# Graph network, three layers: how many tiles of a ring round are fetched row by row

## The diff under test

Only slot 14 keeps a tile that comes by single rows: SyncE fetches 96 of them in chunks of 32, ScalarE 32, four behind each of the first eight relus of a round. The last tile of slot 13 is gathered by GpSimd. Both engines use one semaphore, `fetched`, and the table of row addresses has one row in place of two.

```diff
-SYNC_GROUP, SHARED_GROUP = 14, 13
-SHARED_BY_SYNC = 48
-CHUNK = 16
-ACT_ROWS = 8
+ROW_GROUP = 14
+BY_SYNC = 96
+SYNC_CHUNK = 32
+ACT_ROWS = 4
...
-                def fetch_rows(b, u, group, count, fetched):
-                    for first in range(0, count, CHUNK):
+                def fetch_rows(b):
+                    freed = l * NG + ROW_GROUP + 1 + S0 - RING
+                    if not isinstance(b, int):
+                        wait_apart(sp, agg_done, b * RING + freed)
+                    elif b or l:
+                        sp.wait_ge(agg_done, b * RING + freed)
+                    for first in range(0, BY_SYNC, SYNC_CHUNK):
...
-                    freed(SHARED_GROUP)
-                    fetch_rows(b, 1, SHARED_GROUP, SHARED_BY_SYNC, shared_fetched)
-                    freed(SYNC_GROUP)
-                    fetch_rows(b, 0, SYNC_GROUP, EP, sync_fetched)
...
-                    if slot in (SYNC_GROUP, SHARED_GROUP):
+                    if slot == ROW_GROUP:
                         tiles = TG - 1
...
-                        act.load(at, row_at[1:2, bass.ds(b * EP + first, ACT_ROWS)])
+                        act.load(at, row_at[0:1, bass.ds(b * EP + first, ACT_ROWS)])
...
-                        if k < (EP - SHARED_BY_SYNC) // ACT_ROWS:
-                            fetch_rows(b, SHARED_BY_SYNC + k * ACT_ROWS)
+                        if k < (EP - BY_SYNC) // ACT_ROWS:
+                            fetch_rows(b, BY_SYNC + k * ACT_ROWS)
...
-                        by_rows = {SYNC_GROUP: sync_fetched, SHARED_GROUP: shared_fetched}
-                        if k in by_rows:
+                        if k == ROW_GROUP:
                             wait_apart(dve, e_done, first_group + (k + 1 + S0))
-                            take(dve, by_rows[k], 16 * EP)
+                            take(dve, fetched, 16 * EP)
```

More of the change, by code:

```diff
@@ L57, in gnn_kernel @@
     assert ND * UT + LAST == -(-nodes // P) and NB == -(-NG // HB) and NGP <= P * GR and NI <= NBU
-    assert REST == RING and EP % CHUNK == 0 and SHARED_BY_SYNC % CHUNK == 0
-    assert (EP - SHARED_BY_SYNC) % ACT_ROWS == 0 and (EP - SHARED_BY_SYNC) // ACT_ROWS < SHARED_GROUP < SYNC_GROUP < RING - 1
+    assert REST == RING and BY_SYNC % SYNC_CHUNK == 0
+    assert (EP - BY_SYNC) % ACT_ROWS == 0 and (EP - BY_SYNC) // ACT_ROWS < ROW_GROUP < RING - 1
     h_table = [nc.dram_tensor(f"h_table{u}", (NR * P, D), f32).ap() for u in range(2)]
@@ L84, in gnn_kernel @@
         far_attr = sb("far_attr", [KA, EP])
-        row_at = sb("row_at", [2, (NFULL + 1) * EP], i32)
+        row_at = sb("row_at", [1, (NFULL + 1) * EP], i32)
         onehot = sb("onehot", [P, NHOT, TG, WIN])
@@ L202, in gnn_kernel @@
         row_at_in = sem("row_at_in")
-        sync_fetched = sem("sync_fetched")
-        shared_fetched = sem("shared_fetched")
+        fetched = sem("fetched")
         e_done = sem("e_done")
@@ L306, in _ @@
                     sp.dma_start(idx[0:EP, :], src_t).then_inc(idx_in, 16)
[L307 to L310, removed]
+                    of_group = src_g.rearrange("(b t) e -> b t e", t=RING * TG)[:, ROW_GROUP * TG + TG - 1, :]
+                    sp.dma_start(row_at[0:1, :].rearrange("a (b e) -> a b e", e=EP), of_group.unsqueeze(0))\
+                      .then_inc(row_at_in, 16)
                 if i == 14:
@@ L338, in far_pass @@
                         sp.dma_start(far_attr[0:KA - 1, :], ea_t[:, bass.ds(g * EP, EP)]).then_inc(f_attr, 16)
-                def fetch_rows(b, u, group, count, fetched):
-                    for first in range(0, count, CHUNK):
+                def fetch_rows(b):
[5 more added lines that the diff above has]
+                    for first in range(0, BY_SYNC, SYNC_CHUNK):
                         with ExitStack() as held:
[L343 to L346, removed]
+                            at = [held.enter_context(sp.register(f"sync_at{next(named)}")) for _ in range(SYNC_CHUNK)]
+                            sp.load(at, row_at[0:1, bass.ds(b * EP + first, SYNC_CHUNK)])
+                            for i in range(SYNC_CHUNK):
+                                row = rows[first + i:first + i + 1, ROW_GROUP, TG - 1, :]
                                 sp.dma_start(row.bitcast(u8), table_row(l, sp, at[i])).then_inc(fetched, 16)
[L349 to L355, removed]
-                    freed(SHARED_GROUP)
-                    fetch_rows(b, 1, SHARED_GROUP, SHARED_BY_SYNC, shared_fetched)
-                    freed(SYNC_GROUP)
-                    fetch_rows(b, 0, SYNC_GROUP, EP, sync_fetched)
                 if l == 0:
@@ L367, in _ @@
                     sp.wait_ge(stored, l * NU * 16 + 16)
-                fetch_body(0)
+                fetch_rows(0)
                 with sp.Fori(1, NFULL) as b:
-                    fetch_body(b)
-                fetch_body(NFULL)
+                    fetch_rows(b)
+                fetch_rows(NFULL)
                 far_passes(sp, load_extra(sp), far_pass)
@@ L591, in fetch_rows @@
                         at = [held.enter_context(act.register(f"act_at{next(named)}")) for _ in range(ACT_ROWS)]
-                        act.load(at, row_at[1:2, bass.ds(b * EP + first, ACT_ROWS)])
+                        act.load(at, row_at[0:1, bass.ds(b * EP + first, ACT_ROWS)])
                         for i in range(ACT_ROWS):
-                            row = rows[first + i:first + i + 1, SHARED_GROUP, TG - 1, :]
-                            act.dma_start(row.bitcast(u8), table_row(l, act, at[i])).then_inc(shared_fetched, 16)
+                            row = rows[first + i:first + i + 1, ROW_GROUP, TG - 1, :]
+                            act.dma_start(row.bitcast(u8), table_row(l, act, at[i])).then_inc(fetched, 16)
                 def edge_body(b, groups):
@@ L612, in edge_body @@
                         if k == 0 and not (isinstance(b, int) and b == 0 and l == 0):
-                            wait_apart(act, agg_done, b * RING + (l * NG + SHARED_GROUP + 1 + S0 - RING))
-                        if k < (EP - SHARED_BY_SYNC) // ACT_ROWS:
-                            fetch_rows(b, SHARED_BY_SYNC + k * ACT_ROWS)
+                            wait_apart(act, agg_done, b * RING + (l * NG + ROW_GROUP + 1 + S0 - RING))
+                        if k < (EP - BY_SYNC) // ACT_ROWS:
+                            fetch_rows(b, BY_SYNC + k * ACT_ROWS)
                 act.wait_ge(stored, l * NU * 16 + 16)
@@ L882, in find_units @@
                                     base_all[0:EP, :].unsqueeze(2).broadcast_to([EP, NGP, TG]), ALU.subtract))
-                dve.wait_ge(row_at_in, 32)
+                dve.wait_ge(row_at_in, 16)
                 own(v.tensor_scalar(row_at[:, :], row_at[:, :], float(D * 4), None, ALU.mult))
@@ L1015, in edge_body @@
                             accumulate(k - 2)
-                        by_rows = {SYNC_GROUP: sync_fetched, SHARED_GROUP: shared_fetched}
-                        if k in by_rows:
+                        if k == ROW_GROUP:
                             wait_apart(dve, e_done, first_group + (k + 1 + S0))
-                            take(dve, by_rows[k], 16 * EP)
+                            take(dve, fetched, 16 * EP)
                         else:
                             dve.wait_ge(e_done, first_group + (k + 1 + S0))
-                        dve.wait_ge(gathered[k], (b + (l * uses_of_slot(k) + 1)) * (16 * (TG - (k in by_rows))))
+                        dve.wait_ge(gathered[k], (b + (l * uses_of_slot(k) + 1)) * (16 * (TG - (k == ROW_GROUP))))
                         add_terms(k, e_ps[k % NE_PS], tiles).then_inc(summed, 1)
```

## The program it belongs to

```python
h_list = [h]                                     # h = relu(layernorm(x)) @ enc_w + enc_b
for l in range(3):
    e = edge_attr @ edge_w[l] + edge_b[l]
    msg = relu(h_list[l][src] + e)               # a row of 512 bytes fetched for every edge
    agg = segment_sum(msg, dst, n_nodes)
    z = (1.0 + eps[l]) * h_list[l] + agg
    z = relu(z @ mlp_w1[l] + mlp_b1[l]) @ mlp_w2[l] + mlp_b2[l]
    h_list.append(relu(z))
return x + (concatenate(h_list, axis=1) @ out_w + out_b)
```

## Where the time went without the edit

| | |
|---|---|
| time, median of 3 runs | 6133.15 us (6132.07 to 6134.43) |
| the profiled execution | 6134.41 us, span 6132.5 us |
| POOL (GpSimd) busy | 4596.9 us, 75% |
| PE (TensorE matmul) busy | 4779.1 us, 78% |
| DVE (VectorE) busy | 1648.2 us, 27% |
| ACT (ScalarE) busy | 991.2 us, 16% |
| indirect gathers by GpSimd | 4827 |
| single rows by SyncE | 13728 |
| single rows by ScalarE | 6240 |
| share of the DMA engines' time, gathers | 18.2% |

### Its profile

The page is one execution under the profiler, slowest core; times in us unless marked ns, Lnnn a source line. Parts: engine busy times, 40 slices in busy tenths (PEclk is TensorE's granted clock), DMA queues, the critical chain, the costliest instruction groups (busy, mean ns, idle before and its releaser), DMA issues.

```text
span 6132.5 us, 99522 instructions
## 1 busy us (share of the span) xinstructions
PE 4779.1 (78%) x14396; PEld 2973.6 (48%) x14397; DVE 1648.2 (27%) x4169; ACT 991.2 (16%) x1597; POOL 4596.9 (75%) x4920
## 2 busy tenths in 40 slices
PE   7877777777777777777777777777777777777777
PEld 5544444444444444444444444444444444444444
DVE  6222222222222222222222222222222222222222
ACT  5111111111111111111111111111111111111111
POOL 7777777777777677777777777767777777777776
PEclk8555555555555555555555555555555555555555
DMA  4222222222222222222222222222222222222222
GB/s 144 65 65 65 65 65 65 65 65 65 65 64 65 64 63 65 65 64 65 65 65 65 63 65 65 65 63 63 65 65 65 63 65 65 65 64 64 65 65 61
DMA packets 226384, 408.03 MB, mean 67 GB/s; under 512 B 102513, under 2 KB 125301, under 8 KB 225317
## 3 DMA queue, kind: packets, MB, share of 16 engines
q0 software_dynamic: 154464, 316.65, 18.2%
q10 hardware_dynamic: 38176, 70.63, 3.8%
q1 hardware_dynamic: 33293, 16.92, 1.0%
HBM read 378.11 MB, written 25.69 MB: 66 GB/s over the span
## 4 chain that ended last, share of the span: by engine, by line
POOL 34%; PE 18%; issue 17%; SPq 14%; DMA 10%; DVE 3%; ACT 3%; ACTq 1%; POOLq 0%; DVEq 0%
POOL rows L410 34%; SPq L347 11%; PE bank L694 10%; DMA rows<-h_table,idx 10%; PE bank L690 6%; SPq L344 3%; DVE rows L951 3%; ACT rows L605 2%; ACTq L595 1%; PE bank L713 0%; PE bank L668 0%; PE bank L715 0%; PE bank L660 0%; ACTq L592 0%; DMA h_table<-rows 0%
## 5 line engine op out<-in xcount | busy, mean ns | idle before, releaser
L410 POOL DMA_INDIRECT rows<-h_table,idx x4827 | 4560.0, 945 | 1507.5 <-issue 1329.8
L694 PEld LDWEIGHTS bank<-onehot,rows 128*128 128x128 f32 x9966 | 2066.5, 303 | 2721.4 <-ACT rows L605 2615.9
L694 PE MATMUL bank<-onehot,rows 128*128 128x64 f32 x9966 | 2213.3, 397 | 1305.9 <-ACT rows L605 1300.7
L690 PE MATMUL bank<-edgew,attr 65*128 65x512 f32 x2496 | 2214.5, 999 | 9.6 <-DMA w2s<-w 9.6
L951 DVE TENSOR_TENSOR rows<-bank,rows 128x512 f32<-128x512 f32 x1248 | 860.3, 689 | 3503.8 <-DMA rows<-h_table,idx 3201.3
L605 ACT ACTIVATE rows<-rows 128x512 f32<-128x512 f32 x1248 | 783.5, 628 | 5054.8 <-DVE rows L951 4809.5
L690 PEld LDWEIGHTS bank<-edgew,attr 65*128 65x128 f32 x2496 | 658.6, 307 | 267.8 <-issue 267.8
L937 DVE TENSOR_TENSOR onehot<-bank,dst_rel 128x256 f32<-128x256 f32 x1248 | 516.8, 414 | 204.6 <-issue 204.6
L947 DVE TENSOR_TENSOR agg_t<-bank,agg_t 128x64 f32 x1248 | 270.2, 217 | 668.6 <-PE bank L694 661.2
L713 PE MATMUL bank<-agg_t,w1s 128*128 (+1 forms) x150 | 149.1, 1097 | 1.5 <-DVE agg_t L947 1.5
L734 PE MATMUL bank<-outw,h_t 128*128 128x128 f32 x588 | 148.7, 396 | 0.7 <-ACT h_t L556 0.7
(11 more groups left out here) (85 smaller groups left out, 459.4 us busy)
## 6 DMA issues: line engine op xcount, KB each, us to landing
rows<-h_table SPq DMA_DIRECT2D x13728, 0.5 KB
rows<-h_table ACTq DMA_DIRECT2D x6240, 0.5 KB
rows<-h_table,idx POOLq DMA_INDIRECT x4827, 2.5
attr<-ea_t ACTq DMA_DIRECT2D x155, 256.0 KB
h_table<-h_n ACTq DMA_DIRECT2D x48, 256.0 KB, 2.2
h_table<-rows SPq DMA_DIRECT2D x24, 256.0 KB, 2.7
out<-out_acc ACTq DMA_DIRECT2D x24, 256.0 KB, 2.3
out_acc<-x_t ACTq DMA_DIRECT2D x4, 1280.0 KB, 11.5
```

The lines of the kernel that those rows point to most:

```text
L410: return g.indirect_dma_start(dst, None, h_table[l % 2], bass.IndirectOffsetOnAxis(ap=index, axis=0))
L690: return nc.tensor.matmul(dst[0:EP, 0:tiles * D], cols, edgew[:, l, 0:tiles * D], start=True, stop=True)
L694: last = nc.tensor.matmul(dst[:, 0:WIN], rows[0:EP, slot, j, :], onehot[0:EP, hot_slot, j, :], start=(j == 0), stop=(j == tiles - 1))
```

## Forecast, written ahead of the run

GpSimd's gathers were taken to bound the kernel, at 1.247 us a slot; 78 more add 97 us, so 6133 + 97 = 6230 us, range 6221 to 6237 us, with chance of slower 0.98.

## Timing with the edit

Run time went up by 1.5%.

| | before | after |
|---|---|---|
| time, median | 6133.06 us (6131.71 to 6135.9, 8 runs) | 6226.66 us (6225.84 to 6227.5, 8 runs) |
| span of the profiled execution | 6132.5 us | 6225.6 us |
| GpSimd's gathers | 4827 | 4905 |
| first to last start of a gather | 59.40 to 6119.18 us | 60.46 to 6211.84 us |
| single rows, SyncE and ScalarE | 13728 and 6240 | 7488 and 2496 |

The kernel became slower by 93.6 us, ratio 1.0152 with a 95% interval of 1.0141 to 1.0163.

A forecast was written before the change was run, and what follows sets the result against it.

The forecast's parts named there:

- GpSimd sets the time: Gathers in the layers: one each 1.247 us, unbroken outside layer turns; 78 more on the path add 97 us.
- What SyncE and ScalarE save is idle time: Single rows each round: SyncE 176 to 96, 70.6 to some 39 us of 77; ScalarE 80 to 32; no gain.
- The strongest way to a faster kernel, a shorter slot: GpSimd's gathers: fewer rows elsewhere shorten 1.247 us; 20 ns less keeps 6133 us, 25 gives 6108; chance of faster 0.01.
- the start of the trace before: Opening, where SyncE still waits and fetches no rows: slot is the same 1.25 us, said against a shorter slot.
- The layer turns stay: Between layers: 10 slots, 12 us, for last groups' sums and table store stay; SyncE may shorten turns a few microseconds.
- The sum: Whole kernel: 6133 + 97 = 6230 us, from 78 added gathers at 1.247 us each.

## Review

### Why the prediction was right

**The main cause.** The change gave GpSimd 78 more indirect gathers, and GpSimd issues its gathers one after the other, without a pause but for the two between layers. The added gather alone, with all the single rows of the kernel before still issued, took 6228.4 us against 6133 us before; with the single rows thinned as in the change but without the gather it was 6131.2 us. So the gathers bring 95.4 us and the thinning of the rows brings back some 2 us by the medians, which is within the noise; together they are the measured 93.6 us.

**GpSimd sets the time (right).** The prediction read this from a beat that nothing breaks, 401 gathers in each 500 us, and not from the busy shares, where GpSimd's 75% is lower than TensorE's 78%. The missing quarter is the gap of 0.30 us behind each gather of 0.94 us. The profile puts the end of some of these gaps down to TensorE (560 before, 779 after), but none of those is longer than 0.3 us either, and no change of another engine moved it. What makes the gap was not tried. A slot of 1.25 us is what a gather costs. A kernel with a gather more still, and no single rows, took 6322.1 us, so the line is straight: 6131.2, 6226.7 and 6322.1 us for 62, 63 and 64 gathers a round, 95.4 us apart each time.

**What SyncE and ScalarE save is idle time (right).** The prediction had SyncE's rows at 70.6 us of a round of 77 us, near the limit and under it. It was nearer than that: 70.6 us is one round from its first row to its last, and while SyncE ran without waiting its rounds followed one another at 75.3 us. The margin was some 2 us and not 6, but it was there, and the step holds. After the change SyncE's 96 rows took 35.4 us (some 39 were expected). It waited 2904.6 us for slots to come free in place of 121.3, and VectorE's 227 us of waiting for late single rows fell to 0.2 us. None of it shortened the kernel beyond the 2 us above, because GpSimd's sequence was not held up by it.

**The strongest way to a faster kernel, a shorter slot (did not come).** If the single rows of the other queues slowed GpSimd, fewer of them would shorten its slot, and 20 ns a slot would have been enough to undo the loss. The two traces give 1.2489 us before and 1.2485 us after, 0.5 ns or 2.3 us in all, and 1.5 us of that are eight longer gathers of the kernel before and not the ordinary slot. With no single rows at all there were still 401 or 402 gathers in 500 us. The argument that carried was the start of the trace before, where the slot was the same although SyncE was not yet fetching rows.

**The layer turns stay (the term that was off).** A turn is GpSimd's pause between the last gather of one layer and the first of the next. The sum took 78 whole slots, 97 us, and left all else at its size; it allowed that SyncE's relief might shorten the turns by a few microseconds. GpSimd's idle time at the two turns fell from 28.8 to 26.4 us, the slots gave back 2.3 us and the opening 1.1 us, and the start and the end took 1.5 us more. So the span grew by 93.1 us and the time by 93.6, and not by 97. The reason allowed for the turns is not the one that the traces show. From the issue of the layer's last store to the next layer's first gather it took 2.94 us before at the first turn and 2.02 us after; over both turns that makes 1.8 of the 2.4 us. The distance is 2.9 us in both kernels with 62 gathers a round, with many single rows and with few, and 2.0 us in the three with 63 and the one with 64. It therefore goes with GpSimd's program and not with the rows. What in that program makes it was not tried.

### What to carry to other kernels

Where one engine issues equal instructions at an unbroken beat, count them: the beat times the number is the time, whatever the busy shares say, and the gap between them belongs to the price. Work moved from that engine to a neighbour paid here although the neighbour's own round was 75.3 us of 77; a longer one was not run. Work moved back costs its whole price, and the neighbour's relief was worth some 2 us of 95. Read the neighbour's round from one start to the next, and not from its first instruction to its last, which left out 5 us here. The share that a neighbour has in the chain of waits (14% here) is no estimate of what its relief would bring.

### What the runs showed of the hardware

- An indirect gather of 64 rows of 512 bytes took 0.90 us of GpSimd and one of 128 rows 0.94 us, each with a gap of 0.30 us behind it. Gathering half a tile saved 2.1 us over 78 gathers, so by this estimate splitting a tile between GpSimd and single rows would gain almost nothing of its 1.25 us.
- GpSimd's beat did not see the other two queues: 256, 128 or no single rows a round left 401 or 402 gathers in 500 us.
- In the opening of the kernel before, one gather took 3.85 us in place of 0.94. In VectorE's timeline two large operations between buffers in SBUF stand beside it:

```profile
88.10 3.85 POOL L410 DMA_INDIRECT rows<-h_table,idx  x1 [0.30 <-issue]
```
```profile
88.02 1.89 DVE L880 TENSOR_TENSOR dst_rel<-rows,onehot 128x1664 f32<-128x1664 int32 x1
89.94 1.88 DVE L884 TENSOR_SCALAR row_at<-row_at 2x3328 int32<-2x3328 int32 x1
```

  They end at 91.82 us and the gather at 91.95 us. The Trainium skill, in "SBUF — State Buffer", section "Who interferes with whom", says that a tensor_tensor with both inputs in SBUF contends with GpSimd's reads, and that an operation such as tensor_scalar, in a mode that uses two ports, holds the port pair shared with GpSimd for its whole length if it was first, while the other waits. The overlap agrees with both, but it wasn't tried by itself. The other long gather of the opening, of 2.00 us from 80.81 us, began 0.27 us after one tensor_tensor of 1.45 us between buffers in SBUF and ended 0.82 us after that one's end. The two cost 4 us in all.
- Behind the opening the order of the two starts decided. Once in a while a gather begins beside VectorE's scaling of `h_t`, which takes 0.48 us. One such place of the kernel before:

```profile
1181.79 0.48 DVE L990 TENSOR_SCALAR agg_t<-h_t,eps 128x512 f32 x1
```
```profile
1181.90 1.18 POOL L410 DMA_INDIRECT rows<-h_table,idx  x1 [0.30 <-issue]
```

  The six traces have 13 gathers over 1.0 us behind the opening, eight of them in the kernel before. Each began 0.09 to 0.25 us after this operation and ended 0.81 or 0.82 us after its end. Of the gathers that began before it, or up to 0.06 us after it, and overlapped it, none took over 1.0 us. Three that began 0.31 to 0.45 us after it took 0.94 to 0.95 us. Here too nothing but the overlap shows it, and it cost 1.5 us in the kernel before.
